# Who spreads the row factors: GpSimd's row spreads given to VectorE and ScalarE, its table builds moved earlier, and six factor buffers for four column tables

### Which function is being tuned?

```python
# x: (1, 16, 2048, 2048), M = 16 channels, I = 2 (rank)
wI = w + eye(M)
ret = einsum('BGMTS,GMN->BGNTS', x, wI)
hq = einsum('BGMTS,BTGIM->BGITS', x, qw1)          # by row T
ret = ret + einsum('BGITS,BTGIM->BGMTS', hq, qw2)
hk = einsum('BGMTS,BSGIM->BGITS', x, kw1)          # by column S
ret = ret + einsum('BGITS,BSGIM->BGMTS', hk, kw2)
ret = ret + x * qdd                                # by row
ret = ret + x * kdd                                # by column
# layer 0, then layer 1 on its result, float32
```

### Which lines change?

GpSimd has six buffers for factors in place of three, and the column tables have four places in place of eight. Row spreads are done by VectorE and ScalarE alone (for steps 1 and 3 of a row stage two chunks each, for step 2 VectorE three and ScalarE one; VectorE issues its chunks at three places of a step in place of one). At the first step of stage 2, GpSimd spreads two chunks and ScalarE none. GpSimd builds eight of the second band's 16 items in tile 1's row stage, and the other eight behind its spread for the next stage. Column tables are loaded in the stage ahead of their use, so those of stage 0 in the join. The factor loads go along, and in tile 0 the saves of column pieces, one build of VectorE and the first two x chunks of tile 1 move later.

```diff
-K_SLOTS = 8
+K_SLOTS = 4
 FIRSTS = RANK + 1
-DEPTHS = {"dve": 3, "pool": 3}
+DEPTHS = {"dve": 3, "pool": 6}
...
         if PHASES[p][0] == "q":
             those = [(layer, slots) for slots in (range(0, 2), range(2, 4)) for layer in range(LAYERS)]
-            by = (("dve", "act", "dve", "act"), ("dve", "pool", "act", "pool"), ("dve", "pool", "pool", "pool"),
-                  ("dve", "pool", "pool", "pool"))[tile]
+            by = ("dve", "act", "dve", "act" if r % 2 else "dve")
...
         elif before == 1:
-            chunks = [("dve", range(0, 2)), ("pool", range(2, 3)), ("act", range(3, 4))]
+            chunks = [("dve", range(0, 1)), ("dve", range(1, 2)), ("pool", range(2, 3)), ("pool", range(3, 4))]
...
             save(1)
-            load_factors(sp, "pool", 8)
-            for i in range(K_SLOTS // 2, K_SLOTS):
-                load_columns(i)
-            load_factors(sp, "pool", 9)
-            load_factors(sp, "dve", 6)
-            load_factors(sp, "pool", 10)
-            load_factors(sp, "pool", 11)
-            save(2)
-            load_factors(sp, "pool", 12)
-            save(3)
+            for b, i in (("pool", 8), ("pool", 9), ("dve", 5), ("pool", 10), ("pool", 11), ("pool", 12), ("dve", 6)):
+                load_factors(sp, b, i)
...
             for step, (tile, p, r) in enumerate(STEPS):
-                if p == 0 and tile == BLOCKS and r == 0:
-                    more_rows(len(items["pool"]))
-                if p == 1:
-
-                    for i in ((2 * tile + 1) * ROUNDS + r, (2 * tile + 2) * ROUNDS + r):
-                        if K_SLOTS <= i < len(K_STEPS):
-                            load_columns(i)
-                    if tile == BLOCKS - 1:
-                        more_rows((DEPTHS["pool"], 0, 1, 1)[r])
-                    if r == ROUNDS - 1 and tile + 1 < len(TILES):
...
+                if p == 0 and tile == BLOCKS - 1 and r == ROUNDS - 1:
+                    more_rows(2)
+                if p:
+
+                    i = (2 * tile + p) * ROUNDS + r
+                    if i < len(K_STEPS):
+                        load_columns(i)
+                if (tile, p, r) == (0, 1, 2):
+                    save(2)
+                if (tile, p, r) == (0, 2, 1):
+                    save(3)
+                if p == 1 and tile == BLOCKS - 1:
+                    more_rows((DEPTHS["pool"] - 2, 2, 2, 2)[r])
+                if (p, r) == ((1, ROUNDS - 1) if tile else (2, 2)) and tile + 1 < len(TILES):
...
                         store(tile, b)
-                        if tile == BLOCKS - 1 and b % 2 == 0:
+                        if tile == BLOCKS - 1 and (b < 3 or b % 2 == 0):
                             more_rows(1)
...
-                if tile == BLOCKS - 1 and (p == 1 and r or p == 2):
-                    for i in itertools.islice(next_rows, 1 if p == 1 else len(items["pool"])):
+                if (tile, p) == (BLOCKS - 1, 1) and r == 1:
+                    for i in itertools.islice(next_rows, BLOCKS * LAYERS * 2):
+                        make(pool, "pool", i)
+                if (tile, p, r) == (BLOCKS - 1, 2, 0):
+                    for i in next_rows:
                         make(pool, "pool", i)
...
                         add_rows(tile, r * HALVES_OF_STEP + s)
-                        if s == LAG:
-                            spread(step + 1)
-                        if s == LAG + 2 and tile == 0 and r < 2:
-                            make(dve, "dve", r + 5)
+                        if s in (1, LAG, LAG + 2):
+                            spread(step + 1, slice(s // 2, s // 2 + 1))
+                        if s == LAG + 2 and tile == 0 and r == 1:
+                            make(dve, "dve", 5)
...
                             spread(step + 1)
+                        if s == 2 and (tile, r) == (0, 0):
+                            make(dve, "dve", 6)
```

More of the change, by code:

```diff
@@ L459, in _ @@
             load_factors(sp, "pool", 1)
-            between = {6: [("dve", 1)], 7: [("pool", 2)], 8: [("dve", 2)], 9: [("pool", 3)], 10: [("dve", 3)],
-                       11: [("pool", 4)], 12: [("dve", 4)], 13: [("pool", 5)], 15: [("pool", 6), ("dve", 5), ("pool", 7)]}
+            between = {6: [("dve", 1)], 7: [("pool", 2)], 9: [("pool", 3)], 10: [("dve", 2)], 11: [("dve", 3)],
+                       12: [("pool", 4)], 13: [("dve", 4)], 14: [("pool", 5)], 15: [("pool", 6), ("pool", 7)]}
             for c in range(6, GROUPS):
@@ L484, in _ @@
             for step, (tile, p, r) in enumerate(STEPS):
-                if p == 0 and tile == BLOCKS and r == 0:
-                    more_rows(len(items["pool"]))
-                if p == 1:
-                    for i in ((2 * tile + 1) * ROUNDS + r, (2 * tile + 2) * ROUNDS + r):
-                        if K_SLOTS <= i < len(K_STEPS):
-                            load_columns(i)
-                    if tile == BLOCKS - 1:
-                        more_rows((DEPTHS["pool"], 0, 1, 1)[r])
-                    if r == ROUNDS - 1 and tile + 1 < len(TILES):
[L497 to L503, removed]
+                if p == 0 and tile == BLOCKS - 1 and r == ROUNDS - 1:
[11 more added lines that the diff above has]
+                if (p, r) == ((1, ROUNDS - 1) if tile else (2, 2)) and tile + 1 < len(TILES):
+                    for b in range(AHEAD_CHUNKS):
+                        if tile:
+                            sp.wait_ge(stored[GROUPS - 1 - b], tile * SIDES * 16)
+                        else:
+                            sp.wait_ge(saved[2], 16)
+                            sp.wait_ge(saved[3], 16)
+                        load_x(tile + 1, b)
                 if p == 2:
@@ L537, in _, with spread @@
         def _(dve):
[L538 to L542, removed]
+            def spread(step, those=slice(None)):
+                for b, layer, slots in [c for c in chunks_of(step) if c[0] == "dve"][those]:
+                    ready_to_spread(dve, step, layer, slots)
+                    spread_all(dve, step, layer, slots, mask if step else same_e).then_inc(filled[b][step % RINGS], 1)
             def add_columns(tile, p, b):
```

### What did one profiled run look like?

The page is one execution under the profiler, slowest core; times in us unless marked ns, Lnnn a source line. Parts: engine busy times, 40 slices in busy tenths (PEclk is TensorE's granted clock), DMA queues, the critical chain, the costliest instruction groups (busy, mean ns, idle before and its releaser), DMA issues.

```text
span 452.7 us, 14254 instructions; the slowest of 8 cores (440.6 to 452.7 us)
## 1 busy us (share of the span) xinstructions
PE 390.7 (86%) x6192; PEld 379.5 (84%) x6192; DVE 305.2 (67%) x360; ACT 262.1 (58%) x383; POOL 165.9 (37%) x183
## 2 busy tenths in 40 slices
PE   7886778788999987898999994578899999999891
PEld 7886767778999987788999984578899999889891
DVE  5877488775789455685689624357588855785781
ACT  1423277669955555659955543235995554667920
POOL 0366789500000055781545459970000006730000
PEclk9969898899999998999999998689999999999997
DMA  7999853535999995404999986800599991001797
GB/s 162 237 289 285 223 144 95 104 98 172 318 315 304 292 169 118 122 3 120 328 314 305 324 263 116 191 4 4 173 312 325 305 327 48 4 4 40 237 267 204
DMA packets 83614, 86.77 MB, mean 192 GB/s; under 512 B 9568, under 2 KB 75616, under 8 KB 83552
## 3 DMA queue, kind: packets, MB, share of 16 engines
q1 hardware_dynamic: 82976, 85.71, 67.7%
q10 hardware_dynamic: 576, 0.14, 0.2%
HBM read 51.76 MB, written 34.08 MB: 190 GB/s over the span
## 4 chain that ended last, share of the span: by engine, by line
PE 62%; ACT 7%; issue 7%; DMA 7%; SPq 6%; DVE 6%; POOL 2%; ACTq 0%; DVEq 0%; POOLq 0%
PE prod L704 38%; PE prod L728 24%; ACT ring L335 7%; DMA tile<-x_tiles 3%; DVE ring L327 2%; SPq L382 2%; DMA pool_factors<-q_factors 2%; DVE tile L558 2%; DMA columns<-tile 1%; SPq L399 1%; SPq L390 1%; DMA tile<-k_factors 1%; SPq L408 1%; POOL q_table L282 1%; DVE tile L269 1%
## 5 line engine op out<-in xcount | busy, mean ns | idle before, releaser
L704 PE MATMUL prod<-tile,ring 128*128 128x128 f32 x2048 | 241.3, 278 | 18.1 <-DMA tile<-x_tiles 10.6
L704 PEld LDWEIGHTS prod<-tile,ring 128*128 128x128 f32 x2048 | 237.9, 191 | 21.6 <-issue 12.9
L728 PE MATMUL prod<-tile,ring 64*64 64x128 f32 x4096 | 141.2, 280 | 33.1 <-issue 11.0
L728 PEld LDWEIGHTS prod<-tile,ring 64*64 64x64 f32 x4096 | 133.3, 138 | 40.5 <-issue 24.4
L558 DVE TENSOR_TENSOR tile<-prod,tile 128x512 f32<-128x512 f32 x128 | 85.9, 688 | 67.5 <-PE prod L728 44.3
L624 ACT ACTIVATE tile<-prod 128x512 f32<-128x512 f32 x128 | 76.4, 602 | 77.4 <-PE prod L728 77.4
L620 ACT ACTIVATE tile<-prod 128x1024 f32<-128x1024 f32 x64 | 65.6, 1024 | 78.5 <-PE prod L704 76.1
L335 ACT ACTIVATE ring<-k_table,same_e 128x384 f32<-128x384 f32 (+1 forms) x152 | 100.6, 856 | 3.2 <-PE prod L704 3.2
L327 POOL TENSOR_TENSOR ring<-q_table,same_e 128x1024 f32<-128x1024 f32 x24 | 44.9, 1894 | 156.6 <-PE prod L704 143.2
L553 DVE TENSOR_TENSOR tile<-prod,tile 128x1024 f32<-128x1024 f32 x61 | 74.6, 1223 | 40.4 <-PE prod L704 39.2
L327 DVE TENSOR_TENSOR ring<-k_table,mask 128x1024 f32<-128x1024 f32 (+1 forms) x86 | 83.8, 1028 | 6.6 <-PE prod L704 5.7
(11 more groups left out here) (31 smaller groups left out, 31.7 us busy)
## 6 DMA issues: line engine op xcount, KB each, us to landing
tile<-x_tiles SPq DMA_DIRECT2D x64, 512.0 KB, 7.9
out_tiles<-tile SPq DMA_DIRECT2D x122, 256.0 KB, 6.8
pool_factors<-q_factors SPq DMA_DIRECT2D x29, 280.0 KB, 7.7
k_table<-columns SPq DMA_DIRECT2D x60, 128.0 KB, 5.2
out_tiles<-tile SPq DMA_DIRECT2D x12, 128.0 KB, 2.4
tile<-k_factors SPq DMA_DIRECT2D x28, 35.0 KB, 4.9
tile<-q_factors SPq DMA_DIRECT2D x3, 280.0 KB, 8.6
columns<-tile SPq DMA_DIRECT2D x4, 128.0 KB
```

Source lines behind the costliest of these rows:

```text
L704: last = pe.matmul(prod[:, i % SLOTS, j, :], ring[:, step % RINGS, slot * GROUP + j, :, :, :].rearrange("p i n e -> p (i n e)"), src[:, at ...
L728: last = pe.matmul(prod[other, i % SLOTS, layer * HALF_GROUP + j, :], ring[here, step % RINGS, row % STEP, layer, :, :].rearrange("p n e - ...
```

### How long did it take before?

| | |
|---|---|
| time, median of 3 (lowest to highest) | 455.19 us (450.66 to 462.1) |
| the profiled execution | 454.5 us; span of the slowest core 452.7 us, of the others 440.6 to 450.5 |
| busy, share of that span | PE 86%, VectorE 67%, ScalarE 58%, GpSimd 37% |
| granted clock, mean | 0.956 of full speed |
| chain that ended last | TensorE 62% of the span, ScalarE 7%, issue 7%, DMA 7%, VectorE 6%, GpSimd 2% |
| TensorE busy, 57 to 105 us (row stage of tile 0) | 38.2 of 48 us |
| TensorE busy, 164 to 206 us (row stage of tile 1) | 34.7 of 42 us |
| DMA share, 110 to 160 us (join of tiles 0 and 1) | 0.99 to 1.03, at 244 to 318 GB/s, TensorE busy 8.4, then 10.0 of every 10 us |

### Faster or slower?

Slower: a run takes 2.2% more time than it did.

The changed kernel takes 462.37 us (461.12 to 463.54, 4 runs) where the kernel before takes 453.12 us in the same comparison (4 runs). The ratio is 1.0222, with a 95% interval of 1.0138 to 1.0306: slower by 1.4 to 3.1%. Medians in this document are over all runs of a kernel; ratios compare the means of those runs in which no die of the chip ran long at a lower clock.

What follows compares the result with a forecast made beforehand. TensorE was taken as the limit in joins and, except in tile 2, row stages. Terms -12.7 + 7 + 1 - 3 + 2 = -5.7, with -3 for the clock, gave 455.2 - 8.7 = 446.5 us, range 438 to 456.

Steps and rivals of the forecast that it cites:

- The step that failed: Joins: column tables and two x chunks moved there add 1 to 2 MB to full DMA engines, costing 2 us.
- The way to a slower time that the prediction named: ScalarE holds back every row step by 2.3 us, TensorE waits 5 us for x per join: about 465 us; slower 0.08.
- Its other half: Row stages: ScalarE holds back every row step by 2.3 us, in the case ending at about 465 us.
- The gain in tile 2's row stage: Tile 2's row stage: no row spread waits for GpSimd any more, worth up to 12.7 us.
- The price for VectorE and ScalarE in the row stages: Row stages: spreading everything in tiles 1 to 3 costs 3.5 us each in tiles 2 and 3, 1 in tile 1.
- Tile 0's row stage: Tile 0's row stage: one VectorE build leaves, ScalarE has one chunk less; 3 us back of 9.8 us TensorE idle.
- The extra 3 us for the clock: Tile 2's row stage: clock had fallen to 0.86, only partly in the idle time; another 3 us gained.

### Why was the prediction wrong?

The prediction was 446.5 us, 8.7 us faster, with a range of 438 to 456. Measured were 462.4 us, 9 us slower.

- **The main cause: work was moved to the end of a queue that was already late.** The change issues the column tables of the next tile's first stage, and the first two x chunks of tile 1, from SyncE in the middle of the join (the last stage of one tile and the first of the next), between x loads and stores. SyncE issues in order, and with the DMA engines full it was more than 20 us behind the computation. The last table of one join was issued at 259.75 us, though its place was free at some 237, and TensorE stood still for 9.13 us; for the x chunks it stood still for 12.31 us. The three joins grew by 13.1, 9.0 and 3.0 us. With the same bytes kept in the joins and only the tables of the next tile's first stage issued from ScalarE's queue, the join of tiles 1 and 2 fell from 70.2 to 62.2 us and the kernel from 462.4 to 454.5 us. With the x chunks early again as well, it took 445.2 us.
- **The step that failed** is the one that put "2 us" on the moved transfers. It priced them as 1 to 2 MB for full DMA engines. At the 244 to 318 GB/s of such a join in the kernel before, this alone is 3 to 8 us, so the term was low even by its own measure. But the bytes were not what cost: with both repairs the joins take 60.8, 63.8 and 60.4 us, against 60.1, 61.2 and 60.1 before the change. What costs is when such a transfer is issued, and that was to be had from the queue's timeline in the kernel before. There too a pair of stores takes 2 to 3.6 us to issue once the join is well under way, and the last pair went out at 261.75 us, 25 us after the products of its stage.
- **The way to a slower time that the prediction named** was that TensorE waits for x by 5 us in each join, as the DMA engines are fuller. It had the right place and the wrong cause and size: only in the first join was the wait one for x, of 12.31 us, and in the others it was for column tables (9.13 and 6.28 us). Its other half, 2.3 us lost in every row step to ScalarE, did not come. Its sum was also low: over the twelve row steps of tiles 1 to 3, 2.3 us each are 28 us by themselves, more than the 10 us between 455 and the 465 it gave.
- **The gain in tile 2's row stage came in the size, but only in part by the cause that was given.** TensorE's idle time beyond that of tile 3's row stage, 12.7 us, was taken for what GpSimd's late builds and spreads cost, and the stage went from 46.9 to 36.5 us (medians). GpSimd's own share was the wait for its spread, 9.6 us (8.6 to 10.1 on all cores); most of the rest on the slowest core, 3.2 us, was a gap for which the profile shows no cause. With only the new split of spreads and the earlier builds in the kernel before, the wait for GpSimd was gone and the stage still took 41.5 us: such gaps, at most 3.2 us on any core before, now made 2.6 to 6.3 us, where the changed kernel has 0.9 to 1.9. So about half of the 10.4 us came with the other part of the change, fewer transfers in the row stages or more factor buffers, which the prediction did not count as a gain.
- **The price for VectorE and ScalarE in the row stages (7 us in tiles 2 and 3, 1 in tile 1) was not paid.** Tile 3's row stage took 35.8 us before and after. ScalarE's load was taken as 34 us by adding mean durations, and it is busy for 29.0 of 36 us with all of it. Its instructions overlap when they stand back to back: eight spreads of 0.95 us take 6.20 us on the timeline, not 7.6. VectorE was busy for 30.7 us where 33 were counted.
- **Tile 0's row stage** was to give 3 us and gave 4.3; with VectorE's build put back into it, and the saves and x loads with it, it took 44.1 in place of 41.7 us, so more than half of the gain hangs on what left that stage. Tile 1's, where 1 us was to be lost, gave 2.8.
- **A gain was overlooked**: with the fourth chunk of the spread that is done at a stage 2's first step no longer ScalarE's, ScalarE is in time for the second step. TensorE's wait of 1.64 us goes, and the first and third joins and the last stage are 1.9 us shorter; with this chunk alone given back to ScalarE, in one run, all of it returned (58.2 to 60.1 us a join, 29.3 to 31.2 for the last stage).
- **The extra 3 us for the clock** were too many. In tile 2's row stage the granted clock did rise from 0.86 to 1.00, but TensorE's 1024 products there were busy for 35.8 us before and 34.6 after, 1.2 us less. The new waits in the joins brought the clock down elsewhere: in the 10 us (130 to 140) that hold most of TensorE's wait for x it was 0.52, the lower of its two levels, and in the next 10 us 0.80, with 73 products where the kernel before does 90 at 1.00. The Trainium skill, TensorE: Matmul & The Clock Gate, section "Part 1: The HAM clock gate", names a busy-ness monitor that gates the clock between full and half rate. The trace agrees with the half rate, by that 0.52.

The miss is thus what is left of two larger ones with opposite signs. The row stages were put at 7.7 us less, and at 10.7 with the clock, and by the medians gave 17.5; the joins were put at 2 us more and took 25.1.

The two halves of the change pull apart: its split of spreads and builds alone, in the kernel before, gives 441.6 us (0.979 of the kernel before), and the traded buffers with the new queue order take some 20 us back. In this second half the row stages of tiles 0 to 2 gain another 3.1, 4.8 and 5.0 us, and the joins lose 15.0, 9.6 and 4.9. Even with the queue repaired the kernel took 445.2 us, so no gain of this half over the 441.6 us without it was shown.

What stays open is why the join of tiles 2 and 3 differs by up to 8 us between cores and came out 3.4 us longer in the run that only moved tile 1's first x chunks, and which part of the second half shortens the row stages.

### What carries over to other kernels?

Price a moved DMA by the moment at which its queue will issue it, not by its bytes: look on the issuing engine's timeline at how far its issues trail the computation, and put whatever a later stage needs first ahead of bulk loads and stores, or on another engine's queue. When one wait is removed, ask which wait stood in its shadow; here the first join gave 7 us for the early x chunks, nothing for the tables on ScalarE's queue and 12.4 us for both. And sum an engine's load from its busy time in a window, as instructions back to back overlap and the sum of their means overstates it.

### What did the runs show of the hardware?

- Issuing takes longer under traffic: in the changed kernel SyncE's pair of stores takes 1.3 us at the start of a join and up to 4.3 us with the DMA engines full, with no semaphore wait between. A pair of tables (half the size) takes SyncE 1.3 to 2.8 us in the joins, and ScalarE 1.2 to 2.4 us where it issues them.
- TensorE's gaps of up to 4.2 us in row stages stand after blocks of some 125 products, and those of over 2.5 us lie where other DMA traffic is dense (shares of 0.60 to 1.04 in the stretches around them). In tile 3's row stage, at a DMA share of 0.02, they stay under 0.7 us. That the one causes the other was not tested.
- Back to back, ScalarE's 128x384 spreads follow each other every 0.75 us though each is recorded with 0.95 us (eight take 6.20 us).
